# Language-model tower: the experts' second-layer weights, bias and norm rows read in place by a register instead of copied per tile

## The diff under test

No copy to down_w is made any more, and its four semaphores go. TensorE, VectorE and GpSimd each load the tile's expert into a register of their own, once per tile, and read down_t at an address worked out from it. The room of down_w stays taken, under the name rows_w, since an earlier stage uses it. Each of the three engines waits once, ahead of its loop, for the loads of down_t.

```diff
+        def expert_part(e, lo, n):
+            return down_t[:, bass.ds(e, 1), lo:lo + n].rearrange("p a w -> p (a w)")
 # SyncE, expert_weights
                 sp.dma_start(up_w[:, r:r + 1, :].bitcast(F32), up_t[:, bass.ds(e, 1), :]).then_inc(S[f"ring{r}"], 16)
-                wait_past(sp, "f_y", k - 3)
-                sp.dma_start(down_w[:, r:r + 1, :], down_t[:, bass.ds(e, 1), :]).then_inc(S[f"ld_d{r}"], 16)
 # GpSimd, loop over the tiles
                     pool.wait_ge(S[f"ga{k % 4}"], 32 * (k // 4 + 1))
-                    pool.wait_ge(S[f"ld_d{k % 4}"], 16 * (k // 4 + 1))
                     wait_past(pool, "n_sum", k - 1)
+                    e = pool.value_load(tile_ei[0:1, k:k + 1], min_val=0, max_val=E - 1)
                     g.tensor_tensor(xb[:, k % 2].rearrange("p (j d) -> p j d", d=D), xg[:, k % 4],
-                                    down_w[:, k % 4, F:F + D].unsqueeze(1).to_broadcast([P, 2, D]), ALU.add).then_inc(S["f_xb"], 1)
+                                    down_t[:, bass.ds(e, 1), F:F + D].to_broadcast([P, 2, D]), ALU.add).then_inc(S["f_xb"], 1)
 # TensorE, down
                 pe.wait_ge(S["f_relu"], 2 * t + 2)
-                pe.wait_ge(S[f"ld_d{s}"], 16 * (count + 1))
+                e = pe.value_load(tile_ei[0:1, bass.ds(t, 1)], min_val=0, max_val=E - 1)
                 wait_past(pe, "n_sum", t - 1)
                 for j in range(2):
                     for ft in range(FT):
                         last = mm(bank[4 + s % 2][:, j * D:(j + 1) * D], hid[:, s % 2, ft, j * P:(j + 1) * P],
-                                  down_w[:, s, ft * D:(ft + 1) * D], start=(ft == 0), stop=(ft == FT - 1))
+                                  expert_part(e, ft * D, D), start=(ft == 0), stop=(ft == FT - 1))
 # VectorE, expert_dve
+                    e = dve.value_load(tile_ei[0:1, bass.ds(k - 3, 1)], min_val=0, max_val=E - 1)
                     dve.wait_ge(S["n_sd"], k - 2)
                     v.reciprocal(rsd[:, s, :], sdv[:, s, :])
                     for j in range(2):
-                        ... in1=down_w[:, q, F + D:F + 2 * D],
+                        ... in1=expert_part(e, F + D, D),
                     for j in range(2):
-                        ... in1=down_w[:, q, F + 2 * D:F + 3 * D], op0=ALU.mult, op1=ALU.add)
+                        ... in1=expert_part(e, F + 2 * D, D), op0=ALU.mult, op1=ALU.add)
```

More of the change, by code:

```diff
@@ L74, in lm_tower @@
         up_w = early.enter_context(nc.sbuf_tensor("up_w", [P, 4, W12], F32R, side="right"))
-        down_w = early.enter_context(nc.sbuf_tensor("down_w", [P, 4, W3], F32, side="right"))
+        rows_w = early.enter_context(nc.sbuf_tensor("rows_w", [P, 4 * W3], F32, side="right"))
         region = [early.enter_context(nc.sbuf_tensor("early", [P, REGION - 4 * N2 - 4 * (W12 + W3)], F32, side="right"))]
@@ L170, in lm_tower @@
         rstd_h = take([V, 4, GA])
-        spare = down_w[0:V, :, :].rearrange("v q w -> v (q w)")[:, 0:7 * GA * D].rearrange("v (q j d) -> v q j d", q=7, j=GA)
+        spare = rows_w[0:V, 0:7 * GA * D].rearrange("v (q j d) -> v q j d", q=7, j=GA)
         h1rows, crows = spare[:, 0:4], spare[:, 4:7]
@@ L308, in lm_tower @@
             e_sd e_ln e_pe e_cp e_tanh e_exp e_cnt e_cnta e_den e_rden w_tr w_trc at_w at_num at_h at_c at_sq at_ss at_sd at_rs at_x at_t at_s r_lg r_gd r_ge row_st0 row_st1 x_mask x_cnt x_hot x_hit x_hotu x_slot ring0 ring1 ring2
-            ring3 ld_d0 ld_d1 ld_d2 ld_d3 ga0 ga1 ga2 ga3 st0 st1 st2 st3 f_tr n_hi n_lo f_up f_relu f_dn f_xb n_sum n_bn
+            ring3 ga0 ga1 ga2 ga3 st0 st1 st2 st3 f_tr n_hi n_lo f_up f_relu f_dn f_xb n_sum n_bn
             n_var n_sd f_ug f_y g_ha n_rs g_x g_tx g_cx s_raw s_v s_e s_l s_dt f_st f_sdm m_xn m_xt m_xtc m_1 m_gel
@@ L524, in _ @@
             pool.wait_ge(S["x_slot"], 1)
+            pool.wait_ge(S["ld_ffn"], 16 * N_FFN)
             for i in range(NX + 2):
@@ L764, in _ @@
             pe.wait_ge(S["x_slot"], 1)
+            pe.wait_ge(S["ld_ffn"], 16 * N_FFN)
             rolling(pe, expert_pe, NX, 4, 2)
@@ L1330, in expert_dve @@
                         rows = pre[:, s, j * D:(j + 1) * D]
-                        last = v.scalar_tensor_tensor(out=rows, in0=rows, scalar=agg[:, s, j, 0:1], in1=down_w[:, q, F + D:F + 2 * D],
+                        last = v.scalar_tensor_tensor(out=rows, in0=rows, scalar=agg[:, s, j, 0:1], in1=expert_part(e, F + D, D),
                                                       op0=ALU.subtract, op1=ALU.mult)
@@ L1337, in expert_dve @@
                         last = v.scalar_tensor_tensor(out=yrow[:, q, j, :], in0=pre[:, s, j * D:(j + 1) * D], scalar=rsd[:, s, j:j + 1],
-                                                      in1=down_w[:, q, F + 2 * D:F + 3 * D], op0=ALU.mult, op1=ALU.add)
+                                                      in1=expert_part(e, F + 2 * D, D), op0=ALU.mult, op1=ALU.add)
                     last.then_inc(S["f_y"], 1)
@@ L1353, in expert_dve @@
                     last.then_inc(S["n_var"], 1)
+            dve.wait_ge(S["ld_ffn"], 16 * N_FFN)
             rolling(dve, expert_dve, NX, 4, 3)
```

## The program it belongs to

```python
E, F, D, EPS = 8, 512, 128, 1e-6
gates, idx = top_2(x @ router_w)              # softmax of the two
for e in range(E):
    h = relu(x @ w1[e] + b1[e]) @ w2[e] + b2[e]
    y = layernorm(x + h, gamma[e], beta[e])
    out = out + where(idx == e, gates, 0).sum(-1)[:, None] * y
```

## Baseline

| what | value |
|---|---|
| time, median of three | 1187.54 us (1184.79 to 1188.48) |
| the profiled execution's span | 1185.0 us |
| its own time | not listed apart from the three runs' |
| busy, TensorE / VectorE / GpSimd / ScalarE | 963.9 / 967.1 / 841.7 / 656.9 us |
| expert stage | from about 174 us to about 343 us of the span |
| copies of up_w, of down_w | 41 of 514.0 KB, 41 of 448.0 KB (4.6 us from issue to landing) |
| stores of the experts' rows | 41 of 128.0 KB (4.0 us from issue to landing) |

### One profiled run, no edit

One profiled execution on the slowest core, in us unless ns is written; L12 is line 12 of the kernel. 1 busy time (PEld: TensorE's weight loads), 2 busy tenths in 40 slices (PEclk: granted clock), 3 DMA queues, 4 the chain that ended last, 5 costly groups with the idle time before them and its releaser, 6 DMA issues. The chain is left out here.

```text
span 1185.0 us, 27412 instructions
## 1 busy us (share of the span) xinstructions
PE 963.9 (81%) x6319; PEld 838.2 (71%) x6319; DVE 967.1 (82%) x2670; ACT 656.9 (55%) x1886; POOL 841.7 (71%) x1179
## 2 busy tenths in 40 slices
PE   7355357999941135999999999999999999995998
PEld 4133357999940024889899999999999999994665
DVE  7655774777757753899999999999999999997897
ACT  6223104555522222677777777777777777773544
POOL 5344105777737741899999999999999999995443
PEclk9999999999985555999999999999999999997999
DMA  8011109999844430000000000000000000000233
GB/s 224 24 52 48 29 17 334 330 335 346 317 139 125 131 108 8 22 19 21 17 17 17 17 17 19 18 20 17 17 17 17 17 20 20 18 14 3 80 97 106
DMA packets 85746, 95.31 MB, mean 80 GB/s; under 512 B 9347, under 2 KB 70701, under 8 KB 85709
## 3 DMA queue, kind: packets, MB, share of 16 engines
q1 hardware_dynamic: 80908, 85.05, 22.2%
q0 software_dynamic: 4800, 9.84, 3.4%
HBM read 25.37 MB, written 24.90 MB: 42 GB/s over the span
## 5 line engine op out<-in xcount | busy, mean ns | idle before, releaser
L1463 DVE SCALAR_TENSOR_TENSOR late<-bank,tap_col,late 128x255 f32<-128x255 f32 (+2 forms) x384 | 154.9, 473 | 0.0
L519 POOL DMA_INDIRECT early<-xd,slot_row x82 | 79.0, 963 | 68.6 <-DVE slot_row L1317 49.8
L1453 DVE SCALAR_TENSOR_TENSOR late<-bank,tap_col,late 128x255 f32<-128x255 f32 (+2 forms) x192 | 92.1, 480 | 12.5 <-ACT late L1107 7.9
L519 POOL DMA_INDIRECT early<-yd,pos_u x68 | 64.4, 947 | 30.4 <-issue 13.1
L600 POOL TENSOR_TENSOR late<-late 128x512 f32<-128x512 f32 x64 | 81.7, 1276 | 5.5 <-DVE late L1501 3.9
L772 PE MATMUL bank<-ident,early 128*128 128x128 f32 x34 | 15.7, 460 | 80.7 <-ACT xT L1046 66.2
L747 PE MATMUL bank<-down_w,early 128*128 128x128 f32 x656 | 79.7, 275 | 0.0
L1023 ACT ACTIVATE early<-bank,up_w 128x256 f32<-128x256 f32 x164 | 68.7, 473 | 19.6 <-PE bank L737 19.5
L642 POOL TENSOR_TENSOR late<-arena,trib_bc 128x512 f32<-128x512 f32 x32 | 42.2, 1322 | 51.8 <-DVE late L1550 48.4
L747 PEld LDWEIGHTS bank<-down_w,early 128*128 128x128 f32 x656 | 76.5, 192 | 0.0
L612 POOL TENSOR_TENSOR late<-late 128x512 f32<-128x512 f32 x64 | 66.7, 1043 | 8.0 <-DVE late L1430 5.1
(11 more groups left out here) (293 smaller groups left out, 3451.2 us busy)
## 6 DMA issues: line engine op xcount, KB each, us to landing
up_w<-arena SPq DMA_DIRECT2D x41, 514.0 KB
down_w<-arena SPq DMA_DIRECT2D x41, 448.0 KB, 4.6
out<-late SPq DMA_DIRECT2D x32, 256.0 KB, 2.3
rows_r<-sd SPq DMA_DIRECT2D x64, 102.0 KB
yd<-early SPq DMA_DIRECT2D x41, 128.0 KB, 4.0
sd<-up_w SPq DMA_DIRECT2D x34, 128.0 KB
late<-late SPq DMA_DIRECT2D x64, 64.0 KB, 1.9
hd<-down_w SPq DMA_DIRECT2D x16, 136.0 KB
```

The lines of the kernel that those rows point to most:

```text
L519: g.indirect_dma_start(out=dst, out_offset=None, in_=src, in_offset=bass.IndirectOffsetOnAxis(ap=rows, axis=0)).then_inc(S[sem], 16)
L1453: v.scalar_tensor_tensor(out=acc[:, s, 2, j:T], in0=P_BC[:, 0:T - j], scalar=tap_col[:, 2, TAPS - 1 - j:TAPS - j], in1=acc[:, s, 2, j:T], ...
L1463: v.scalar_tensor_tensor(out=acc[:, s, n, j:T], in0=P_X[:, n * T:(n + 1) * T - j], scalar=tap_col[:, n, TAPS - 1 - j:TAPS - j], in1=acc[:, ...
```

## Timing with the edit

The kernel now needs 0.54% more time.

| | before | after |
|---|---|---|
| time, median | 1187.12 us (7 runs) | 1192.46 us (7 runs) |
| ratio after / before | | 1.0054, 95% interval 1.0038 to 1.0070 |
| the profiled execution's time and span | not listed apart / 1185.0 us | 1192.41 / 1190.7 us |

A forecast was written before the change was run, and what follows sets the result against it. The prediction took the DMA engines (share 0.93) and TensorE (143.16 of 154 us busy) as both nearly full in the expert stage. It summed 1187.5 - 11 + 12 to about 1189 us, between 1174 and 1206.

The forecast's parts named there:

- 11 us gained at most: Expert stage: taking 448 of some 1,220 KB per tile off the DMA engines gains at most 11 us, TensorE bounding next.
- 12 us of register loads on TensorE: Between the two layers on TensorE: 0.3 us of each tile's load stays open, 41 x 0.3 = 12 us added.
- GpSimd comes to 3.6 to 3.9 us a tile with its load: GpSimd's gathers, add and issue take about 3.2 us a tile, with load 3.6 to 3.9; not much below old pace.
- VectorE has room for its load: Expert stage: VectorE, busy 107.8/41 = 2.6 us a tile, can take its register load.
- What the change moves: Expert stage: 448 of some 1,220 KB per tile leave the DMA engines; no term for SyncE's queue.
- The other way to slower: On TensorE: load and register work, 0.71 us, fully open every tile, 29 us against 11 gained, 1206 us; slower 0.41.

## Review

### Why the prediction came near the time, and where its steps failed

The prediction was 1189 us, no change, from 11 us gained at most against 12 us of register loads on TensorE. Measured were 1192.46 us, a ratio of 1.0054 (1.0038 to 1.0070): within the range of 1174 to 1206 us, but slower where the sum said no change. The same had a chance of 0.22, slower one of 0.41.

**The main cause** is a sum of three terms, two of them new costs that outweigh the relief. The relief from the copies is about 9 us: with the register loads taken out (a fixed expert) and the load of the attention's rows held back, the kernel took 1176.61 us against 1185.55, a ratio of 0.9922. Of this 8.2 us came in the last 33 tiles. The register loads give about 10 us back: with them in, and the rows' load still held back, the ratio was 1.0005. The last 5.8 us, which are the net loss within the noise, come from the rows' load: a 2.2 MB transfer for a later stage that the change doesn't name. It stands behind the copies in SyncE's queue; with the copies of the second layer gone it was issued at 180.61 instead of 185.10 us and ran beside the third tile's gather, so that this tile's transposes began 3.4 us later. One wait that holds it back takes the ratio from 1.0054 (1.0038 to 1.0070) to 1.0005 (0.9995 to 1.0015).

Step by step:

- *The DMA engines and TensorE are both nearly full, so that the copies' removal gives at most 11 us.* This held. It gave 9 us once nothing else was in the way, and TensorE was then busy for 84.85 of 85 us of the steady part (81.89 before).
- *0.3 us of each load stands open on TensorE, 12 us in all.* This is the step that failed: the size was near what all three engines lost (about 10 us), but the place was wrong: about half of that was GpSimd's, and TensorE's idle time before the second layer's matmuls was 2.2 us in the whole stage. The load (498 ns in the median) and the address work (46 ns a piece) ran while TensorE still worked through the first layer: the first tile's load began at 190.0 us, and the first-layer matmuls ahead of its second layer ended at 192.97.
- *GpSimd comes to 3.6 to 3.9 us a tile with its load and can't go much below the old pace.* This held, and it should have been a term of the sum. In 27 tiles of the steady part GpSimd's add waited for nothing but its own load and register work, and these turns took 3.4 to 3.9 us. Taking GpSimd's load out, the rows' load held back in both, moved the ratio from 1.0005 to 0.9964, 4.9 us.
- *VectorE has room for its load, at 2.6 us busy a tile.* Whether this held stays open. Taking the loads of VectorE and TensorE out as well gave another 0.42% (0.9964 to 0.9922), 5.0 us, and how these divide between the two engines wasn't tried. TensorE showed little idle time; on VectorE the gap between the two pairs of norm passes grew from 0.10 to 0.21 us a tile (4.2 us in the stage before, 8.5 after), with 57 ns of address work in it.
- *What the change moves* was not asked of SyncE's queue. The prediction named the removed bytes and not that the transfers behind them would be issued sooner, so that this cost, 5.8 us, stood at nothing in its sum.

So the sum came within 3.5 us partly by luck. Its two terms were each some 2 us too large (11 for a gain of about 9, 12 for loads of about 10) and cancelled, with all of the loads' cost booked on TensorE, where about half was GpSimd's; the 5.8 us of the rows' load were missing, and they are the miss. The other way to slower that was named (0.71 us open on TensorE per tile, 1206 us) did not occur.

A page of the Trainium skill bears on the rows' load: "DMA: Bandwidth & Descriptors", section "Queues, rings and completion order", says that each DMA engine goes round the queues that have work, packet by packet. By that rule a gather from GpSimd's queue shares with the rows' load from SyncE's, neither passing it nor standing wholly behind it; the trace agrees so far as the third tile's transposes, which waited for that gather, began at 189.72 us, 8.55 us behind its second issue, while the rows' load, issued at 180.61 us ahead of that second gather, took 14.6 us and landed at about 195 us.

### What to carry to other kernels

When transfers leave a queue, look at what stands behind them: here a large load for a later stage was issued 4.5 us sooner, and by running beside a gather that the pipeline's start needed it cost 5.8 us. What a register load per tile costs depends on the engine: here TensorE, with work queued, showed 2.2 us of idle time for 41 of them, while taking GpSimd's out gave 4.9 us. Sum up each engine's full turn with its issue gaps, not its busy time, and add the load to it before you call it room. Bytes taken off a nearly full transfer are worth what the next bound leaves: here 448 of 1,220 KB a tile were worth 0.78% of the time.

### What the runs showed of the hardware

- GpSimd's register load held its engine up in both places tried. Moved ahead of the gathers, it ran beside the add of the turn before (from 282.60 to 283.01 us in one turn, the add from 282.63 to 283.35), and yet the next gather began 0.56 us behind the add in the mean, 0.9 us at most (17.4 us in 31 waits), where it began 0.15 us behind it in the kernel before. Why it does so isn't shown. TensorE's longer load left 2.2 us of idle time in 41 tiles.
- A register load from SBUF took 283 ns at best on GpSimd (291 in the median) and 297 ns at best on TensorE. "DMA: Bandwidth & Descriptors" of the Trainium skill, section "Latency and other measured facts", puts the floor of a `tensor_load` at about 600 ns; here the measurement decides.
- In the first tiles pairs of first-layer matmuls took 0.63 us, later 0.40 us, though the granted clock reads 1.00 in both stretches. In the kernel before the slow matmuls end at about 188.5 us; after the change, where TensorE sat idle for 3.78 us ahead of the third tile, at about 195 us. It may be part of the late start, which no run isolates: the third tile came 3.4 us late, the fourth 4.5 us.
